# Attentional factorization machine on eight cores: the first group of samples gathered and multiplied as two streams of 64

## The chip, the cores and the metric

The kernel runs on the eight cores of one Trainium2 chip. Each core takes an eighth of the batch, 512 samples, and no core talks to another. The metric is the time of the slowest core on the device in microseconds (us). Each core has its engines: TensorE (PE), VectorE (DVE), ScalarE (ACT), GpSimd (POOL) and SyncE (SP), which run their own instruction streams and meet at semaphores.

## What is computed

```python
linear_part = jnp.sum(lin_table[x], axis=1)
embd = V_table[x]                                  # [4096, 40, 64]
pw = embd[:, :, None, :] * embd[:, None, :, :]     # all pairs of fields
h = relu(einsum('bijk,ka->bija', pw, W1) + b1)
scores = einsum('bija,ao->bijo', h, W2) + b2
probs = softmax(scores, axis=2)
weighted_embd = sum(sum(probs * pw, axis=2), axis=1)
return sigmoid(linear_part + weighted_embd @ Wf + bf)[:, 0]
```

`x` is 4096 samples by 40 fields, each an index into a table of 100000 rows; K is 64, everything is float32. Since a pair (i, j) and a pair (j, i) have the same product, the kernel scores 820 pairs of 40 fields and mirrors them.

## The kernel before

A core has two groups of 256 samples. A group is two halves of 128: the half is the upper or lower 64 partitions of the transposed embeddings, the 128 samples are columns. The 128 rows of one gather (L342, an indirect DMA that POOL issues) are one field of 128 samples of one half; a field takes two gathers, and a block of four fields takes eight, so that a group has ten blocks and 80 gathers. At most two gathers are in flight (`FLIGHT`), and between two of them POOL either fills a scratch tile (L340, `filled`, 128x256) or copies a square (below).

PE turns a block (four transposes, L368) into a PSUM bank, ACT copies it to `et` in SBUF (L444). DVE multiplies pairs (L556): for field f it takes fields 0 to f from `et` and field f itself, in the first group from the PSUM bank (`et,ps` in the profile), in the second from `et`, and writes 128 columns per pair into the ring `prod` of six units. A unit is 8 pairs, 1024 columns, for both halves at once; there are 205 of them, 102.5 for each group. For each unit PE makes the hidden layer (`hidden`, L398), ACT applies the ReLU (`hid`, L528), and PE reduces it with w2 (`scores`, L411), two units of one after two of the other. Scores gather in a PSUM bank for a block of 32 units (`BLOCKS`), are staged, transposed (L372) and copied to `seq` (L460), from where POOL copies them run by run into the full table `square` (L312 and L313, two copies for each field). DVE then does the softmax in steps, and the weighted sum comes from Gram matrices that PE makes from `et` (L386, eleven parts of up to twelve samples, L377).

The order on PE is written out in tables of units. `FIELDS_AT[g][i]` is the unit before which block i of group g is turned, `PARTS_AT` and `GRAM_AT` do the same for the Gram parts; PE waits there if the gathers have not landed. `SQUARES_AT` lists the gathers of the second group behind which POOL copies one square. Gathers of a group count from 0 to 79. Everything else runs as its semaphores let it.

Of the kernel before, what the change touches and what calls it, by code (L numbers as in the profile page):

```python
# [12 lines left out]
P = 128  # L13
# [6 lines left out]

UNIT = 2 * FPC

SEGMENT = UNIT
# [39 lines left out]
def attentional_fm(nc, x_idx, lin_first, lin_last, W1, b1, W2, b2, Wf, bf, sorting, out):  # L63
# [14 lines left out]
    GRAM_PARTS = [(b, min(GRAM_ROWS, P - b)) for b in range(0, P, GRAM_ROWS)]  # L78
# [12 lines left out]
    for g, f, a, n, q in RUNS:  # L91
        while n:
            m = min(n, SEGMENT - q % SEGMENT)
            SEGMENTS.append((g, f, a, m, q))
            a, n, q = a + m, n - m, q + m

    BASE = [sum(BLOCKS[:n]) for n in range(NB + 1)]
# [4 lines left out]
    with ExitStack() as ctx:  # L102
# [16 lines left out]
        idx = sb("idx", [P, G, FH], I32)  # L119
# [5 lines left out]
        seq = sb("seq", [P, HALVES, LASTQ])  # L125
# [10 lines left out]
        linp = sb("linp", [P, G, HALVES, NET])  # L136
        inter = sb("inter", [P, G * HALVES])
# [12 lines left out]
        idx_loaded = [sem(f"idx_loaded{g}") for g in range(G)]  # L150
# [7 lines left out]
        lin_done = sem("lin_done")  # L158
        prod_ready = sem("prod_ready")
# [25 lines left out]
        EVENTS += [(PARTS_AT[g][n], ("part", g, n)) for g in range(G) for n in range(len(GRAM_PARTS))]  # L185
# [21 lines left out]
        def read_by_products(use):  # L207
# [4 lines left out]
            return len([s for s in SEGMENTS if s[0] == 0 and s[1] // FPC <= TURNS[before][2]])  # L212
# [9 lines left out]
        def segment_with(q):  # L222
            return 1 + max(n for n, s in enumerate(SEGMENTS) if s[4] <= q)
# [56 lines left out]

        def squares_until(n):

            rectangles = sum(BASE[m + 1] > RECT for m in range(n + 1) if m < NB - 1)
            return len([r for r in SQUARES if r[4] + r[3] <= UNIT * BASE[n + 1]]) + rectangles
# [20 lines left out]
        def _(pool):  # L305
            def square_run(run):
                g, f, a, n, q = run

                pool.wait_ge(emptied, done("block", block_of((q + n - 1) // UNIT)))

                if n > 1:
                    nc.gpsimd.tensor_copy(square[:, g, :, a:f, f], seq[:, :, q:q + n - 1])  # L312
# [43 lines left out]
        def _(pe):  # L356
# [73 lines left out]
            for u in range(scored, NU):  # L430
                scores(u)
# [250 lines left out]
```

## Time and profile before

| | us |
|---|---|
| median of 3 runs (lowest, highest) | 441.98 (441.39, 442.72) |
| the profiled execution | 440.16 |
| its span on the slowest core, core 3 | 437.6 |
| spans of the eight cores | 432.1 to 437.6 |
| PE busy | 377.4 (86%) |
| DVE busy | 291.3 (67%) |
| ACT busy | 282.7 (65%) |
| POOL busy | 243.4 (56%) |

The span is from the first to the last instruction; the 2.6 us between it and the execution's time lie around it. In the trace an instruction of a group stands with its line, engine, operation and the tiles it writes and reads, `out<-in`; "idle before" is how long its engine did nothing ahead of it, and the name behind the arrow is what released it. PE's matmuls are pipelined, so a busy PE is not one at its peak. The transposes of a block stand as one row of four, the hidden layer of one unit as eight matmul records.

### The profile page before, as it was taken

Reading aid. Unit: us, or ns where it says so; the run is one execution under the profiler, and the core shown is the slowest. Engines: PE = TensorE matmul, PEld = TensorE weight load, DVE = VectorE, ACT = ScalarE, POOL = GpSimd, SP = SyncE. Lnnn points to the kernel's source line nnn. Section 1 sums busy time; section 2 is a strip of 40 time slices with the busy share of each in tenths; the row PEclk is TensorE's granted clock in tenths of the full one; section 3 lists DMA queues with packets and bytes.
Section 4 is the critical chain, followed back from the end, with each engine's and each line's share of the span. In section 5 each row is a group of like instructions: output and inputs, shape, how many; then the busy total and the mean of one; then the engine's idle time right before and its main releaser. Section 6 shows DMA issues by size and latency. Waiting matters only on the chain.

```text
span 437.6 us, 10670 instructions; the slowest of 8 cores (432.1 to 437.6 us)
## 1 busy us (share of the span) xinstructions
PE 377.4 (86%) x3681; PEld 129.0 (29%) x3681; DVE 291.3 (67%) x353; ACT 282.7 (65%) x329; POOL 243.4 (56%) x447
## 2 busy tenths in 40 slices
PE   0223599999999999999999999999999999999930
PEld 0010122222212222222222222666535674332210
DVE  0231575698777777877888877433859964539975
ACT  1012356767777876778777877766688766678641
POOL 5777767777667777876789877782015000030310
PEclk9997889999999999999999999999999999999985
DMA  3111011111111110111000000000000000000000
GB/s 32 21 22 21 19 20 23 21 23 18 20 20 21 22 24 18 22 21 21 17 15 15 17 20 20 17 14 3 1 1 3 2 3 1 2 1 0 1 1 0
DMA packets 6538, 6.18 MB, mean 14 GB/s; under 512 B 3796, under 2 KB 3928, under 8 KB 6488
## 3 DMA queue, kind: packets, MB, share of 16 engines
q0 software_dynamic: 5120, 5.34, 6.8%
q8 instruction: 31, 0.51, 0.5%
q1 hardware_dynamic: 1368, 0.19, 0.3%
q14 instruction: 19, 0.16, 0.1%
HBM read 5.51 MB, written 0.00 MB: 13 GB/s over the span
## 4 chain that ended last, share of the span: by engine, by line
PE 79%; POOL 7%; issue 6%; DVE 5%; DMA 2%; ACT 1%; POOLq 0%; DVEq 0%; ACTq 0%
PE ps L398 43%; PE ps L411 21%; PE ps L386 9%; POOL raw L342 6%; PE ps L377 3%; PE ps L368 3%; POOL filled L340 2%; DVE prod L556 1%; PE ps L372 1%; DVE num L590 1%; DMA raw<-lin_first,idx 1%; DMA raw<-lin_last,idx 1%; DVE square L582 1%; DVE mx L580 0%; DVE square L587 0%
## 5 line engine op out<-in xcount | busy, mean ns | idle before, releaser
L528 ACT ACTIVATE hid<-ps,b_col 128x1024 f32<-128x1024 f32 x205 | 223.3, 1113 | 85.0 <-PE ps L398 80.1
L398 PE MATMUL ps<-prod,w 64*64 64x512 f32 x1640 | 216.5, 618 | 7.0 <-DVE prod L556 5.1
L556 DVE TENSOR_TENSOR prod<-et 128x1024 f32<-128x1024 f32 (+7 forms) x137 | 126.9, 961 | 54.3 <-PE ps L398 45.8
L556 DVE TENSOR_TENSOR prod<-et,ps 128x1024 f32<-128x1024 f32 (+7 forms) x138 | 122.9, 942 | 34.4 <-PE ps L398 22.7
L411 PE MATMUL ps<-hid,w_slot 128*32 128x512 f32 x820 | 111.0, 610 | 0.1
L342 POOL DMA_INDIRECT raw<-lin_first,idx x80 | 81.1, 1014 | 26.4 <-issue 21.5
L342 POOL DMA_INDIRECT raw<-lin_last,idx x80 | 81.5, 1019 | 25.4 <-issue 22.5
L398 PEld LDWEIGHTS ps<-prod,w 64*64 64x64 f32 x1640 | 52.3, 134 | 115.1 <-issue 111.3
L312 POOL COPY square<-seq 128x2 f32<-128x2 f32 (+34 forms) x77 | 24.1, 313 | 84.8 <-ACT seq L460 84.6
L340 POOL MEMSET filled<- 128x256 f32 x114 | 36.3, 318 | 17.8 <-issue 6.4
L386 PEld LDWEIGHTS ps<-scaled,et 64*40 64x40 f32 x1024 | 40.3, 159 | 16.2 <-issue 16.2
L368 PE MATMUL ps<-ident,raw 128*128 128x128 f32 x80 | 14.8, 315 | 34.1 <-DMA raw<-lin_last,idx 34.1
L386 PE MATMUL ps<-scaled,et 64*40 64x40 f32 x1024 | 42.7, 249 | 0.8 <-issue 0.7
L411 PEld LDWEIGHTS ps<-hid,w_slot 128*32 128x32 f32 x820 | 16.5, 108 | 85.5 <-issue 85.4
L444 ACT COPY et<-ps 128x512 f32<-128x512 f32 x20 | 11.7, 586 | 33.2 <-PE ps L368 19.7
L368 PEld LDWEIGHTS ps<-ident,raw 128*128 128x128 f32 x80 | 9.6, 155 | 51.6 <-issue 51.6
L313 POOL COPY square<-seq 128x2 f32<-128x2 f32 (+19 forms) x80 | 23.7, 297 | 0.0
L539 DVE TENSOR_REDUCE linp<-raw 128x2 f32<-128x8 f32 x20 | 3.2, 161 | 29.3 <-DMA raw<-lin_last,idx 29.3
L472 ACT COPY gram<-ps 104x480 f32<-104x480 f32 (+1 forms) x22 | 12.0, 547 | 14.5 <-PE ps L386 14.2
L322 POOL COPY square<-seq 128x88 f32<-128x88 f32 (+2 forms) x6 | 4.7, 784 | 19.3 <-ACT seq L460 19.3
L482 ACT ACTIVATE scaled<-et,wf_col 128x480 f32<-128x480 f32 (+1 forms) x22 | 14.8, 674 | 0.0
L377 PEld LDWEIGHTS ps<-ident,gram 104*128 104x128 f32 x80 | 10.4, 201 | 14.0 <-issue 14.0
(38 smaller groups left out, 99.1 us busy)
## 6 DMA issues: line engine op xcount, KB each, us to landing
raw<-lin_first,idx POOLq DMA_INDIRECT x80
raw<-lin_last,idx POOLq DMA_INDIRECT x80
idx<-x_idx SPq DMA_DIRECT2D x2, 40.0 KB, 2.4
ident<-sorting SPq DMA_DIRECT2D x1, 64.0 KB
w<-W SPq DMA_DIRECT2D x2, 16.0 KB
b_col<-b SPq DMA_DIRECT2D x2, 0.2 KB
w_col<-W SPq DMA_DIRECT2D x2, 0.2 KB
wf_col<-Wf SPq DMA_DIRECT2D x2, 0.2 KB
```

The lines of the kernel that those rows point to most:

```text
L312: nc.gpsimd.tensor_copy(square[:, g, :, a:f, f], seq[:, :, q:q + n - 1])
L313: nc.gpsimd.tensor_copy(square[:, g, :, f, a:f + 1], seq[:, :, q:q + n]).then_inc(squared, 1)
L340: nc.gpsimd.memset(filled[:], 0.0).then_inc(fills, 1)
L342: nc.gpsimd.indirect_dma_start(out=raw[:, r // HALVES, ROW * (r % HALVES):ROW * (r % HALVES + 1)], out_offset=None, in_=(lin_first, lin_la ...
L368: mm = nc.tensor.transpose(ps[:, bank, P * j:P * (j + 1)], raw[:, FPC * i + j, 1:1 + HALVES * K], ident[:])
L377: mm = nc.tensor.transpose(ps[:, bank, P * j:P * j + GP], gram[0:GP, FPC * i + j:P * F:F], ident[0:GP, 0:GP])
L386: mm = nc.tensor.matmul(ps[K * h:K * h + F, bank, F * r:F * (r + 1)], et[half, g, b + r:F * P:P], scaled[half, n % 2, :, r], start=True, s ...
L398: mm = nc.tensor.matmul(ps[K * xy:K * (xy + 1), 2 * (u % 2) + h, :], w1[half, :], prod[half, u % RING, BANK * xy:BANK * (xy + 1)], start=T ...
L411: mm = nc.tensor.matmul(ps[32 * c:32 * c + 32, SCORE_BANKS[n % 2], :], w2_slot[:, 32 * t:32 * t + 32], hid[:, u % HRING, BANK * h:BANK * ( ...
L482: nc.scalar.activation(scaled[:, n % 2, :, 0:rows], et[:, g, :].rearrange("p (f b) -> p f b", b=P)[:, :, b:b + rows], ACT.Identity, scale= ...
L528: nc.scalar.activation(hid[:, u % HRING, :], z, ACT.Relu, bias=b1_col[:, 0:1]).then_inc(hid_ready, 1)
L556: ins = nc.vector.tensor_tensor(ring[:, at:at + P * n].rearrange("p (n c) -> p n c", c=P), et[:, g, P * a:P * (a + n)].rearrange("p (n c) ...
```

## The change

The first group runs as two streams of 64 samples. `idx` gets three index tables instead of two. For stream 0, partitions 0 to 63 hold the indices of samples 0 to 63 and partitions 64 to 127 those of the same samples moved by one field, so one gather brings two fields; stream 1 does it for samples 64 to 127. A block of eight gathers holds eight fields of one stream. Work is counted in cells of 64 columns: a unit is still 1024 columns, now 16 pairs of 64 in the first group and 8 pairs of 128 in the second, which is otherwise as before. Stream 0 covers units 0 to 51.25, stream 1 those to 102.5.

With it go: more and smaller products in the first group (177 instead of 138), a Gram part table for it with twelve parts, a copy of scores by stream and half of the partitions (four instructions for each), and the linear terms, which sit on 128 partitions for two fields of 64 samples and are added up by a matmul with the folded identity at the end. The tables `FIELDS_AT[0]`, `PARTS_AT[0]` and `SQUARES_AT` are new. `SQUARES_AT` has 37 entries instead of 38.

```diff
@@
-SEGMENT = UNIT
+CELL = 64
+CELLS = UNIT * P // CELL
+STREAMS = ((0, 1), (0, 1), (1, 2))
+SEGMENT = CELLS
@@
-FIELDS_AT = ((0, 1, 3, 7, 15, 24, 32, 44, 58, 74), (90, 98, 100, 106, 111, 120, 130, 140, 151, 158))
-PARTS_AT = (tuple(range(146, 157)), tuple(range(167, 178)))
+FIELDS_AT = ((0, 2, 8, 18, 32, 46, 50, 55, 63, 78), (90, 98, 100, 106, 111, 120, 130, 140, 151, 158))
+PARTS_AT = (tuple(range(145, 157)), tuple(range(167, 178)))
@@
-SQUARES_AT = tuple(range(2, 24)) + tuple(range(27, 36)) + tuple(range(50, 57))
+SQUARES_AT = tuple(range(8, 27)) + tuple(range(44, 62))
@@
-            for g in range(G):
-                sp.dma_start(idx[:, g, :], x_idx[g]).then_inc(idx_loaded[g], 16)
+            sp.dma_start(idx[0:CELL, 0, :], x_idx[0, 0:CELL, :]).then_inc(idx_loaded[0], 16)
+            sp.dma_start(idx[0:CELL, 1, :], x_idx[0, CELL:P, :]).then_inc(idx_loaded[1], 16)
+            sp.dma_start(idx[CELL:P, 1, 0:FH - HALVES], x_idx[0, CELL:P, HALVES:FH]).then_inc(idx_loaded[1], 16)
+            sp.dma_start(idx[:, 2, :], x_idx[1]).then_inc(idx_loaded[2], 16)
@@
+                    k, h = divmod(r, HALVES)
+                    stream, column = (2, r) if g else (2 * k // F, 2 * HALVES * (k % (F // 2)) + h)
@@
-                        in_offset=bass.IndirectOffsetOnAxis(ap=idx[:, g, r:r + 1], axis=0)).then_inc(
+                        in_offset=bass.IndirectOffsetOnAxis(ap=idx[:, stream, column:column + 1], axis=0)).then_inc(
@@
+            pe.wait_ge(lin_summed, 1)
+            for stream in range(2):
+                mm = nc.tensor.matmul(ps[CELL * stream:CELL * (stream + 1), 3, 0:HALVES], fold[:],
+                                      lin_cells[:, HALVES * stream:HALVES * (stream + 1)], start=True, stop=True)
+            mm.then_inc(lin_folded, 1)
             for use in events_at(NU):
                 turn(use)
@@
+                        for h in range(HALVES):
+                            to = seq[here, h, at:at + cells].rearrange("p (t v r e) -> p e t v r", v=4, r=FPC, e=2)
+                            for e in range(2):
+                                ins = nc.scalar.activation(to[:, e], src[CELL * e:CELL * (e + 1), h, first:until],
+                                                           ACT.Identity, bias=b2_col[here, 0:1])
@@
+            act.dma_start(idx[CELL:P, 0, 0:FH - HALVES], x_idx[0, 0:CELL, HALVES:FH]).then_inc(idx_loaded[0], 16)
@@
-                field = et[:, g, P * f:P * (f + 1)]
+                field = et[:, g, first + wide * f:first + wide * (f + 1)]
                 if g == 0:
-                    field = ps[:, bank_of(("fields", 0, f // FPC)), P * (f % FPC):P * (f % FPC + 1)]
+                    field = ps[:, bank_of(("fields", 0, field_block(stream, f))), wide * (f % UNIT):wide * (f % UNIT + 1)]
@@
                 if step[1:] == (len(PARTS) - 1, "max"):
+                    dve.wait_ge(lin_folded, 1)
+                    nc.vector.tensor_copy(linear[:, 0:HALVES], ps[:, 3, 0:HALVES]).then_inc(linear_ready, 1)
```

How PE's stream begins, before (`raw` is a block of gathered fields that is turned, `prod` a unit of products, four matmuls for a unit, `hid` a unit's hidden layer):

```order
L368 MATMUL ps<-ident,raw 128x128 x4
L398 MATMUL ps<-prod,w 64x512 x4
L368 MATMUL ps<-ident,raw 128x128 x4
L398 MATMUL ps<-prod,w 64x512 x8
L368 MATMUL ps<-ident,raw 128x128 x4
L398 MATMUL ps<-prod,w 64x512 x4
L411 MATMUL ps<-hid,w_slot 32x512 x4
L398 MATMUL ps<-prod,w 64x512 x8
L411 MATMUL ps<-hid,w_slot 32x512 x4
L398 MATMUL ps<-prod,w 64x512 x4
L368 MATMUL ps<-ident,raw 128x128 x4
```

And the same engine and place after the change:

```order
L414 MATMUL ps<-ident,raw 128x128 x4
L446 MATMUL ps<-prod,w 64x512 x8
L414 MATMUL ps<-ident,raw 128x128 x4
L446 MATMUL ps<-prod,w 64x512 x8
L459 MATMUL ps<-hid,w_slot 32x512 x4
L446 MATMUL ps<-prod,w 64x512 x8
L459 MATMUL ps<-hid,w_slot 32x512 x4
L446 MATMUL ps<-prod,w 64x512 x8
L459 MATMUL ps<-hid,w_slot 32x512 x4
L414 MATMUL ps<-ident,raw 128x128 x4
```

Two units instead of one stand behind block 0, and six instead of two between blocks 1 and 2.

POOL's stream behind gather 44 of the second group, before (the last number of a copy is the number of pairs that it moves, for both halves):

```order
L342 DMA raw<-lin_first,idx 128x65
L340 MEMSET filled 128x256
L342 DMA raw<-lin_last,idx 128x65
L340 MEMSET filled 128x256
L342 DMA raw<-lin_first,idx 128x65
L340 MEMSET filled 128x256
L342 DMA raw<-lin_last,idx 128x65
L340 MEMSET filled 128x256
```

And the same engine and place after the change:

```order
L388 DMA raw<-lin_first,idx 128x65
L352 COPY square<-seq 128x2x19
L353 COPY square<-seq 128x2x20
L388 DMA raw<-lin_last,idx 128x65
L352 COPY square<-seq 128x2x20
L353 COPY square<-seq 128x2x21
L388 DMA raw<-lin_first,idx 128x65
L352 COPY square<-seq 128x2x21
L353 COPY square<-seq 128x2x22
```

Where memsets stood behind gathers 44 to 49, two copies stand; this goes on to gather 61, where before it began at 50 and ended at 56.

## Rows read from the trace of the kernel before

**Rows 1.** The page, part 2, 40 slices of 10.9 us: busy tenths, granted TensorE clock.
```profile
PE   0223599999999999999999999999999999999930
...
PEclk9997889999999999999999999999999999999985
```

**Rows 2.** Timeline of PE: start us, us, instructions, idle before and releaser.
```profile
41.21 1.09 PE L368 MATMUL ps<-ident,raw 128*128 128x128 f32 x4 [6.71 <-DMA raw<-lin_last,idx]
...
54.62 1.09 PE L368 MATMUL ps<-ident,raw 128*128 128x128 f32 x4 [5.04 <-DMA raw<-lin_last,idx]
55.64 1.99 PE L398 MATMUL ps<-prod,w 64*64 64x512 f32 x8
...
59.15 1.95 PE L398 MATMUL ps<-prod,w 64*64 64x512 f32 x16
...
62.02 1.95 PE L398 MATMUL ps<-prod,w 64*64 64x512 f32 x16
...
69.67 1.09 PE L398 MATMUL ps<-prod,w 64*64 64x512 f32 x8
```

**Rows 3.** The same view, turns of the second group at units 120, 130 and 140.
```profile
235.19 0.66 PE L368 MATMUL ps<-ident,raw 128*128 128x128 f32 x4
...
250.14 0.66 PE L368 MATMUL ps<-ident,raw 128*128 128x128 f32 x4
...
265.84 0.66 PE L368 MATMUL ps<-ident,raw 128*128 128x128 f32 x4
```

**Rows 4.** Timeline of POOL: gather 8, a memset, gathers 48, 56, 58 and 64 of the second group.
```profile
12.44 0.94 POOL L342 DMA_INDIRECT raw<-lin_last,idx  x1 [0.27 <-issue]
...
206.11 0.33 POOL L340 MEMSET filled<- 128x256 f32 x1
...
220.93 0.95 POOL L342 DMA_INDIRECT raw<-lin_last,idx  x1 [0.17 <-issue]
...
238.59 1.77 POOL L342 DMA_INDIRECT raw<-lin_last,idx  x1 [0.16 <-issue]
...
244.87 1.37 POOL L342 DMA_INDIRECT raw<-lin_last,idx  x1 [0.16 <-issue]
...
256.34 1.28 POOL L342 DMA_INDIRECT raw<-lin_last,idx  x1 [0.37 <-issue]
```

**Rows 5.** Timeline of DVE: first gather block landed, first products after block 2.
```profile
14.99 0.17 DVE L539 TENSOR_REDUCE linp<-raw 128x2 f32<-128x8 f32 x1 [3.63 <-DMA raw<-lin_last,idx]
...
43.08 6.27 DVE L556 TENSOR_TENSOR prod<-et,ps 128x512 f32<-128x512 f32 x9 [1.78 <-issue]
```

**Rows 6.** Windows, the gathers alone: us, POOL busy (x instructions), PEclk, DMA share, GB/s.
```profile
137.31:205.04 67.73, 38.66 (x40) 1.00 0.11 21
205.04:226.06 21.02, 11.70 (x10) 1.00 0.09 17
226.06:244.87 18.81, 9.34 (x7) 1.00 0.08 15
```

**Rows 7.** Timeline of DVE where the products pass to the second group.
```profile
198.95 1.77 DVE L556 TENSOR_TENSOR prod<-et 128x128 f32<-128x128 f32 x5
```

**Rows 8.** Timeline of POOL, a square copied late; then L312 alone, 175 to 205 us.
```profile
234.17 0.85 POOL L312 COPY square<-seq 128x68 f32<-128x68 f32 x1
...
L312 POOL COPY square<-seq x11: 265/288/304, 175.8 to 197.4; 128x40 f32<-128x40 f32 x1, 128x42 f32<-128x42 f32 x1, 128x44 f32<-128x44 f32 x1, 128x46 f32<-128x46 f32 x1
```

**Rows 9.** Groups by line and form: times, busy us, mean ns, idle before.
```profile
L556 DVE TENSOR_TENSOR prod<-et,ps 128x1024 f32<-128x1024 f32 x70 | 83.7, 1218 | 18.7 <-PE ps L398 17.4 <-issue 0.9
...
L460 ACT ACTIVATE seq<-ps,b_col 128x256 f32<-128x256 f32 x10 | 4.2, 477 | 0.0
...
L556 DVE TENSOR_TENSOR prod<-et,ps 128x128 f32<-128x128 f32 x10 | 2.8, 283 | 2.7 <-issue 1.7 <-PE ps L398 1.0
```

**Rows 10.** Timeline of DVE: the first maximum over squares.
```profile
307.19 0.98 DVE L580 TENSOR_REDUCE mx<-square 128x20 f32<-128x800 f32 x1
```

**Rows 11.** Timeline of PE near the end, the last turn.
```profile
420.50 0.63 PE L372 MATMUL ps<-ident,stage 128*128 128x128 f32 x4 [0.88 <-ACT stage L490]
```

More of the change, by code:

```diff
@@ L77, in attentional_fm @@
     GP = K * (HALVES - 1) + F
[L78 removed]
+    GRAM_PARTS = ([(b + c, min(GRAM_ROWS, CELL - c)) for b in range(0, P, CELL) for c in range(0, CELL, GRAM_ROWS)],
+                  [(b, min(GRAM_ROWS, P - b)) for b in range(0, P, GRAM_ROWS)])
+    FIRST_PART = (0, len(GRAM_PARTS[0]))
     assert GRAM_ROWS * F <= BANK
@@ L90, in attentional_fm @@
     SEGMENTS = []
[L91 to L95, printed above, removed]
+    cell = 0
+    for stream, (g, width) in enumerate(STREAMS):
+        for f, a, n in runs_of(g, F):
+            while n:
+                m = min(n, (SEGMENT - cell % SEGMENT) // width)
+                SEGMENTS.append((stream, f, a, m, cell))
+                a, n, cell = a + m, n - m, cell + width * m
+    assert cell == CELLS * NU
+    STARTS = (0, PAIRS, 2 * PAIRS)
+    LEAD, GAP = 20, 28
     BASE = [sum(BLOCKS[:n]) for n in range(NB + 1)]
@@ L149, in attentional_fm @@
         slot_ready = sem("slot_ready")
-        idx_loaded = [sem(f"idx_loaded{g}") for g in range(G)]
+        idx_loaded = [sem(f"idx_loaded{i}") for i in range(len(STREAMS))]
         landed_free = [sem(f"landed_free{i}") for i in range(FREE)]
@@ L184, in attentional_fm @@
         EVENTS += [(turn_of_batch(n), ("block", n)) for n in range(NB)]
-        EVENTS += [(PARTS_AT[g][n], ("part", g, n)) for g in range(G) for n in range(len(GRAM_PARTS))]
+        EVENTS += [(PARTS_AT[g][n], ("part", g, n)) for g in range(G) for n in range(len(GRAM_PARTS[g]))]
         EVENTS += [(GRAM_AT[g][i], ("gram", g, i)) for g in range(G) for i in range(NET)]
@@ L211, in read_by_products, with field_block @@
                 return 0
-            return len([s for s in SEGMENTS if s[0] == 0 and s[1] // FPC <= TURNS[before][2]])
+            return len([s for s in SEGMENTS if STREAMS[s[0]][0] == 0 and field_block(s[0], s[1]) <= TURNS[before][2]])
+        def field_block(stream, f):
+            return f // FPC if stream == 2 else NET // 2 * stream + f // (2 * FPC)
         def block_of(u):
@@ L320, in square_rectangle @@
                 for h in range(HALVES):
-                    pairs = seq[:, h, UNIT * first:UNIT * end].rearrange("p (i j) -> p i j", j=UNIT)
+                    pairs = seq[:, h, seq_at(UNIT * first):seq_at(UNIT * end)].rearrange("p (i j) -> p i j", j=UNIT)
                     nc.gpsimd.tensor_copy(square[:, 1, h, rows, EARLY:F], pairs)
@@ L503, in before @@
                 for g in range(G):
-                    for n in range(len(GRAM_PARTS)):
+                    for n in range(len(GRAM_PARTS[g])):
                         if PARTS_AT[g][n] - 1 == u:
@@ L543, in product @@
             def product(number):
-                g, f, a, n, q = SEGMENTS[number]
-                dve.wait_ge(emptied, done("fields", g, max(f, a + n - 1) // FPC))
-                u = q // UNIT
-                end = (q + n - 1) // UNIT
+                stream, f, a, n, cell = SEGMENTS[number]
+                g, width = STREAMS[stream]
+                dve.wait_ge(emptied, done("fields", g, field_block(stream, max(f, a + n - 1))))
+                end = (cell + width * n - 1) // CELLS
                 if end >= RING:
@@ L622, in _ @@
             for number in range(len(SEGMENTS)):
-                g, f, a, n, q = SEGMENTS[number]
-                while summed < G * NET and summed <= NET * g + max(f, a + n - 1) // FPC:
+                stream, f, a, n, cell = SEGMENTS[number]
+                g, width = STREAMS[stream]
+                while summed < G * NET and summed <= NET * g + field_block(stream, max(f, a + n - 1)):
                     linear_part(*divmod(summed, NET))
```

111 lines of the change are left out of this document (74 added, 37 removed).

## The prediction

> **What bounds the kernel now.** I read the page's busy slices first. TensorE (PE) is at 2, 2, 3 and 5 tenths in slices 2 to 5 and at 9 from slice 6 to slice 38 [rows 1]; so there are two stretches with something to win, the first 55 us and the last 20, and in between only PE's own work counts. The timeline of PE's start says what it waits for: the transposes of field blocks 0 to 3 of the first group are all held by a gather that lands, block 2 at 41.21 and block 3 at 54.62 us; unit 15, behind the transposes of block 4, starts at 69.67 with no wait named [rows 2]. Gathers thus set a beat of 13.4 us per block of eight, and a block gives PE less than that: pairs 11 to 36, which block 1 opens, are 3.25 units. After 69 us a pair of units takes 2.87 us of PE when nothing comes between (59.15 to 62.02) [rows 2], 1.435 us each.
>
> The question I then asked is who is late next if PE runs ahead. That is not in the shares of the page, since POOL is only half busy. I laid the gathers of the second group beside the PE turns that need them. PE takes blocks 5, 6 and 7 (before units 120, 130 and 140) at 235.19, 250.14 and 265.84 us [rows 3]. The last gathers of these blocks are issued at 220.93, 238.59 and 256.34 [rows 4]; a gather lands 2.55 us after its issue (12.44 to 14.99) [rows 4, 5], a little more where its issue is stretched. PE's slack is therefore 11.7, 9.0 and 6.9 us. It shrinks: PE nearly catches the gathers at unit 140. Blocks 8 and 9 have more, since the Gram parts slow PE's walk through units 146 to 156.
>
> **Why the gathers slow down.** The windows give POOL's pace [rows 6]: 40 gathers in 67.73 us before 205.04, 1.69 us a step; then 10 in 21.02 us, 2.10 a step; then, with a square copied after each, 7 in 18.81, 2.69 a step. The change of pace falls six microseconds after VectorE (DVE) takes its first product whose two inputs are both SBUF (198.95) instead of one in PSUM [rows 7]. Single rows agree: the issue of a gather, 0.94 us at 12.44, takes 1.77 at 238.59, and the first copy of a square, 0.29 us in the middle of eleven, takes 0.85, while the memset between gathers, which reads nothing, stays at 0.33 [rows 4, 8]. So a POOL instruction that reads SBUF is held up by these products; a step with a square has three such instructions, one with a memset has one.
>
> The Trainium skill states this as a lock (page "SBUF — State Buffer", section "SBUF: two separate sides"): a GpSimd instruction that reads SBUF and a DVE instruction with two SBUF inputs shut each other out for the whole instruction. By that rule the length of a copy hardly matters and its number does. The memset at 0.33 us agrees.
>
> **What the change does, part by part.**
> 1. Start. A gather of 128 rows now brings two fields of 64 samples, so block 0 opens 36 pairs of 64 columns, 2.25 units, block 1 brings it to 8.5, then 18.75, 33 and 51.25, all of stream 0, then 53.5, 59.75, 70, 84.25 and 102.5. Gathers, their number and their beat stay. PE runs units 0 and 1 after block 0, units 2 to 7 after block 1 (six units, 8.6 us and the low clock, inside the 13.4 us beat), and waits for block 2 at 41.2 us as now, but at unit 8 rather than 3. DVE can write from 43.08 [rows 5], PE has unit 8 at about 43.9. Units 8 to 17 cost 10 x 1.435 = 14.4 us and some 1.5 at the low clock that the rows after a wait show (four transposes 1.09 us against 0.66, eight products 1.99 against 1.09 [rows 2, 3], 1.3 us together and a little in the next), so unit 18 comes at 59.8, when block 3 has landed (54.4). Its transposes, the copy and the first product add 2.3: 62.1. Now unit 15 is at 69.67, unit 18 at 69.7 + 3 x 1.435 = 74.0. The gain at the start is 11.9 us. The idx loads are split over two queues; they are as large as before, and landed for the first gather at 3.79 us.
> 2. DVE in the first group. 177 products in place of 138 with the same columns. From 1.22 us for 1024 columns and 0.28 for 128 [rows 9] a product costs 0.15 us and 1.04 ns a column; 39 more are 5.9 us over 102.5 units, 1.32 a unit against PE's 1.435. DVE stays ahead and the ring of six covers it. If that cover went it would cost its overhang, at most the 3 us of blocks 8 and 9.
> 3. ScalarE. The score blocks of the first group leave PSUM in 4, 8, 4 and 6 instructions, not 2 each, of 0.48 us or less [rows 9], about 1 to 2 us more at each of them; hidden results can be late behind that and PE waits perhaps 1 us over all. I take the gain at unit 98 as **11 us**. That is a term with little weight, as the next step shows.
> 4. POOL, the step that decides. Squares of the first group can only be filled once stream 1's pairs are scored, so they move: 19 short ones at gathers 8 to 26 and 18 at gathers 44 to 61 of the second group, where there were 31 before gather 36 and 7 at 50 to 56. And the locked stretch starts 11 us sooner, at 194, near gather 33. Gather 32 was issued 8 steps before 205.04, at 191.5 [rows 6]; with 8 squares fewer ahead of it (each a little cheaper than a memset) say 191.9. Then 1.69 + 11 x 2.10: gather 44 at 216.7.
>    A step with a square: between 2.10 (a memset's step) and 3.14 (the mean of the last two of the seven, 238.59 to 244.87 [rows 4]). I take 2.60, just under the mean of 2.69, because the moved squares are 38 to 72 elements where the seven were 62 to 76.
>    Block 5: gather 47 at 216.7 + 3 x 2.60 = 224.5, landed 227.1; PE is there at 235.19 - 11 = 224.2: short 2.9 us. While PE waits DVE stops too and POOL is free, which gives back about a quarter (2.60 falls to about 1.7 for the part of the wait after the ring is full): wait 2.2. Block 6: gather 55 at 223.8 + 8 x 2.60 = 244.6, landed 247.2, PE at 241.3: short 5.9, wait 4.4. Block 7: gather 63 at 243.1 + 7 x 2.60 + 2.10 = 263.4, landed 266.0, PE at 261.4: short 4.5, wait 3.4. Sum of waits 10.0. PE is at unit 140 at 264.8 against 265.84: **1.0 us of the 11 is left**.
> 5. After unit 140. Gathers 64 to 79 run 7 us later than now (256.34 to 263.4) and land by 298 for a turn at 314; the squares behind them, some forty short copies, move by the same 7 us, to about 305, and the first maximum that needs them stands at 307.19 [rows 10]. Covered, barely; a microsecond more would push products, which the ring hides. One more Gram part (12 of at most 12 rows, not 11) has no more matmuls.
> 6. End. PE gets two small matmuls between the last scores and the last turn, in the 0.88 us in which it waits for the staged scores [rows 11]: nothing. DVE gets one copy of 128x2 from PSUM in its unbroken tail; the nearest row is the 0.17 us sum that leaves 128x2 [rows 5], with the gap to the next 0.3 us. The added sum lies before waits for ScalarE's exponential.
>
> Sum: 437.6 - 1.0 + 0.3 = 436.9 us of span, 439.5 for that execution (440.16 now). The median now is 441.98; less 0.7 it is **441.3 us**.
>
> **Rivals.**
> - Given back (the forecast). For it: the slack of 6.9 us at block 7 is smaller than the 11 us gained before any gather is later. Own range 438 to 445, for steps of 2.38 to 2.85 us and, at the upper end, a cold restart: after 5.0 us of waiting PE's first two groups took 1.3 us longer [rows 2, 3]; after waits of 3 to 4 us I take nothing. The sum moves 1.4 us for each 0.1 us of that step.
> - Cheap squares. If a locked square costs what a memset's step does, 2.10, the waits are 1.0, 1.4 and 0.8 us, 7.8 us stay, 434.5. For it: short copies; against it: the seven steps measured, 2.69 in the mean [rows 6].
> - No late gather at all: 441.98 - 11 + 0.3 = 431.3. It would need gathers that keep 1.69 us though DVE's products come sooner.
> - Slower: the locked squares, twice and a half as many, cost 3.1 us a step as the last two did. Waits 3.3, 7.4 and 6.0 us make 16.7 against 11 gained: 5.7 lost, 448.0. It decides from 2.67 us a step upwards, and 2.69 is the measured mean, so this side is near. By the skill's lock rule, which counts reading instructions and not elements, the step would be 2.69 and the sum 442.6.
> - The start gains less than 11 us. That costs nothing down to about 1 us, as the gathers decide.
>
> **How the numbers follow.** Given back 0.50, cheap squares 0.20, no late gather 0.07, slower 0.18, and 0.05 for other losses on the slow side. A measurement here tells 0.3% (1.3 us) from no change. Of the forecast's half I put 0.15 below 440.65, 0.22 within and 0.13 above 443.3. Faster 0.15 + 0.20 + 0.07 = 0.42; same 0.24; slower 0.34. The range takes all of the first two and the near part of the slow case: 433.5 to 447.5.
>
> **What would show it.** In the changed kernel PE should start block 2 at about 41.2 us and wait for no landing again in the first group; unit 18's turn near 60. The second group's blocks 5, 6 and 7 should show PE's transposes released by a gather, 2 to 4 us each, and block 7's turn near 265. POOL's step from gather 44 to 61 should be about 2.6. If no transpose of the second group waits, the step on POOL is wrong; if block 2 of the first group comes later, the step on the start is. It would be wrong as a whole if PE's waits came from ScalarE or DVE in the first group.

## The result, and the profile after

| | before | after |
|---|---|---|
| median of 4 runs each (lowest, highest), us | 441.69 (441.29, 442.72) | 446.97 (446.25, 448.2) |
| the profiled execution, us | 440.16 | 447.47 |
| spans of the eight cores in it, us | 432.1 to 437.6 | 438.1 to 445.8 |

The changed kernel is slower: the ratio is 1.012 (95% interval 1.0083 to 1.0157). The forecast of 441.3 us, no loss, was wrong. The time lies inside the stated range (433.5 to 447.5), at its upper end, and nearest to the rival "slower", 448.0.

The page of the kernel after, of core 1: 40 slices of 11.1 us (PE, granted clock, POOL), then the shares of the chain that ended last.

```profile
PE   0329989889999899999969699899999999999930
...
POOL 5777776776677677778699997778006000030310
PEclk9968899999999899999998999999999999999995
...
PE 36%; POOL 30%; issue 19%; DMA 10%; DVE 3%; ACT 2%; POOLq 1%; DVEq 0%; ACTq 0%
```

Against [rows 1] PE reaches 9 tenths in the fourth slice instead of the sixth, some 22 us sooner. But it now has a 6 in slices 21 and 23, about 222 to 256 us, where it had 9; POOL is at 9 in slices 21 to 24 and the clock shows an 8 in slice 22. POOL and its DMAs are 40% of the chain that ended last: gathers now decide.

PE's turns on core 3, the core of all rows of before (start us, us, instructions, idle before and releaser). L414 is a block's turn; L446, L459, L418 are the hidden layer, the scores and a turn of staged scores.

```profile
43.44 0.66 PE L414 MATMUL ps<-ident,raw 128*128 128x128 f32 x4
...
60.72 0.66 PE L414 MATMUL ps<-ident,raw 128*128 128x128 f32 x4
...
83.80 0.65 PE L414 MATMUL ps<-ident,raw 128*128 128x128 f32 x4
...
195.16 0.66 PE L414 MATMUL ps<-ident,raw 128*128 128x128 f32 x4
...
231.57 0.63 PE L414 MATMUL ps<-ident,raw 128*128 128x128 f32 x4 [0.74 <-DMA raw<-lin_last,idx]
...
251.84 1.09 PE L414 MATMUL ps<-ident,raw 128*128 128x128 f32 x4 [5.28 <-DMA raw<-lin_last,idx]
252.85 1.99 PE L446 MATMUL ps<-prod,w 64*64 64x512 f32 x8
254.77 1.11 PE L418 MATMUL ps<-ident,stage 128*128 128x128 f32 x4
...
270.06 0.66 PE L414 MATMUL ps<-ident,raw 128*128 128x128 f32 x4
```

These are the turns at units 8, 18, 32, 98, 120, 130 and 140. The turns of units 120, 130 and 140 stood at 235.19, 250.14 and 265.84 [rows 3]. The first two are now released by a gather, the second after 5.28 us. Behind it PE's transposes take 1.09 and 1.11 us instead of 0.66 and 0.63, and from 251.84 to 255.81 us the granted clock is 0.50, the lower of its two levels (1.2 of 2.4 GHz). All eight cores wait for gathers here; the waits at units 120, 130 and 140 sum to between 6.0 and 8.9 us on a core.

The kernel before on the same core, then the kernel after, from the turn at unit 32 to that at unit 98; columns are us, busy us (x instructions) of PE, PEld, DVE, ACT, POOL, then PEclk, DMA share, GB/s.

```profile
96.22:199.89 103.67, 101.52 (x824) 24.34 (x820) 81.86 (x91) 76.50 (x78) 78.18 (x151) 1.00 0.11 21
```

```profile
83.80:195.16 111.36, 103.75 (x832) 24.97 (x828) 85.36 (x123) 80.08 (x88) 80.62 (x145) 1.00 0.12 21
```

And what PE waited for in that stretch of the kernel after (us in total, times, longest):

```profile
PE ps L446 <- DVE prod L631: 3.5, 6, 1.6
PE ps L446 <- issue: 2.1, 2, 1.2
PE ps L418 <- ACT stage L562: 1.1, 1, 1.1
PE ps L418 <- issue: 0.6, 1, 0.6
```

PE's idle time, the stretch less its busy time, is 7.6 us where it was 2.2, all of it before a locked product or a late gather exists. Two more block turns fall into the stretch (1.2 us). So the lead of 12.4 us at unit 32 is 4.7 at unit 98. The eight cores' median turn at unit 98 is 5.1 us earlier than before (191.3 against 196.5).

POOL on core 3, gathers 44 to 47 of the second group ([rows 4] counts from 1: what it calls gathers 48, 56, 58 and 64 are gathers 47, 55, 57 and 63 here and in the prediction):

```profile
219.41 1.18 POOL L388 DMA_INDIRECT raw<-lin_first,idx  x1 [0.16 <-issue]
220.60 1.23 POOL L352 COPY square<-seq 128x38 f32<-128x38 f32 x1
221.74 0.67 POOL L353 COPY square<-seq 128x40 f32<-128x40 f32 x1
222.56 1.30 POOL L388 DMA_INDIRECT raw<-lin_last,idx  x1 [0.15 <-issue]
...
228.82 0.97 POOL L388 DMA_INDIRECT raw<-lin_last,idx  x1 [0.15 <-issue]
```

Three steps take 9.41 us, 3.14 each. No core has dearer ones: the same three take 2.76 to 2.94 us each on the other seven. On core 3 the eighteen steps with a square, gathers 44 to 62, average 2.55, since those made while PE waits and products pause are cheaper (1.5 to 1.7). A copy of 38 elements takes 1.23 us where one of 128x40 to 128x46 took 0.27 to 0.30 outside the locked stretch [rows 8].

The last stretch on core 3, PE from unit 100 to unit 140, after (the same columns; before it was 61.34 us long, PE busy 61.34, clock 1.00):

```profile
199.37:270.06 70.69, 63.75 (x508) 16.64 (x504) 49.96 (x61) 49.18 (x55) 61.41 (x79) 0.95 0.09 15
```

It is 9.35 us longer for the same 508 matmuls: 6.0 are the two waits, 2.4 are matmuls that run longer at the low clock (63.75 less 61.34), 0.9 smaller gaps. So core 3 is 4.2 us behind at unit 140 (270.06 against 265.84) and 5.0 at the end (442.6 against 437.6).

Core 3 lost least; the spans of the other seven cores grew by 5.9 to 10.0 us. It was not an ordinary core in the kernel before: its stretch from unit 32 to unit 98 took 103.7 us there where five of the other cores took 99.3 to 99.8, so PE came late to the turns of the second group and the gathers had got ahead. On an ordinary core there was hardly any slack at unit 140. The kernel before, PE and POOL of core 4, then PE of core 5:

```profile
262.18 0.66 PE L368 MATMUL ps<-ident,raw 128*128 128x128 f32 x4
```

```profile
258.46 1.25 POOL L342 DMA_INDIRECT raw<-lin_last,idx  x1 [0.17 <-issue]
```

```profile
246.78 0.63 PE L368 MATMUL ps<-ident,raw 128*128 128x128 f32 x4 [0.79 <-DMA raw<-lin_last,idx]
263.33 0.63 PE L368 MATMUL ps<-ident,raw 128*128 128x128 f32 x4 [0.80 <-DMA raw<-lin_last,idx]
```

With 2.55 us from issue to landing core 4 had 1.2 us of slack at unit 140 where core 3 had 6.9. Cores 2 and 6 had as little and core 1 had 2.5; cores 0, 5 and 7 waited already, at units 130 and 140.

### The profile page after: what moved, and what is told of

Same layout as the page of the kernel before. It is cut to its first block, busy times and chain, and to the rows that moved or that the text cites. A ratio compares the mean times of both kernels' runs of the same rounds, so it can differ in the third digit from the quotient of the medians.

```text
span 445.8 us, 10825 instructions; the slowest of 8 cores (438.1 to 445.8 us)
## 1 busy us (share of the span) xinstructions
PE 382.2 (86%) x3685; PEld 129.8 (29%) x3685; DVE 292.9 (66%) x395; ACT 287.9 (65%) x345; POOL 251.7 (56%) x448
## 4 chain that ended last, share of the span: by engine, by line
PE 36%; POOL 30%; issue 19%; DMA 10%; DVE 3%; ACT 2%; POOLq 1%; DVEq 0%; ACTq 0%
POOL raw L388 20%; PE ps L446 15%; PE ps L434 9%; PE ps L459 8%; POOL filled L386 6%; DMA raw<-lin_last,idx 5%; DMA raw<-lin_first,idx 4%; PE ps L423 3%; POOL square L352 2%; POOL square L353 2%; ACT hid L601 1%; PE ps L414 1%; DVE square L657 1%; DVE num L665 1%; DVE mx L655 0%
## 5 line engine op out<-in xcount | busy, mean ns | idle before, releaser
L446 PE MATMUL ps<-prod,w 64*64 64x512 f32 x1640 | 219.3, 626 | 16.3 <-DVE prod L631 7.5
L631 DVE TENSOR_TENSOR prod<-et,ps 128x1024 f32<-128x1024 f32 (+14 forms) x177 | 123.9, 767 | 41.2 <-PE ps L446 16.7
L459 PE MATMUL ps<-hid,w_slot 128*32 128x512 f32 x820 | 112.4, 617 | 0.1
L446 PEld LDWEIGHTS ps<-prod,w 64*64 64x64 f32 x1640 | 52.9, 136 | 126.9 <-issue 123.4
L352 POOL COPY square<-seq 128x2 f32<-128x2 f32 (+34 forms) x77 | 30.5, 396 | 81.0 <-ACT seq L523 80.8
L459 PEld LDWEIGHTS ps<-hid,w_slot 128*32 128x32 f32 x820 | 16.5, 108 | 86.3 <-issue 86.2
L414 PE MATMUL ps<-ident,raw 128*128 128x128 f32 x80 | 13.9, 300 | 28.9 <-DMA raw<-lin_last,idx 28.9
L498 ACT COPY et<-ps 128x512 f32<-128x512 f32 x20 | 11.7, 583 | 24.3 <-issue 14.3
L353 POOL COPY square<-seq 128x2 f32<-128x2 f32 (+19 forms) x80 | 25.6, 321 | 0.0
L543 ACT COPY gram<-ps 104x480 f32<-104x480 f32 (+2 forms) x23 | 12.2, 529 | 15.7 <-PE ps L434 15.5
L414 PEld LDWEIGHTS ps<-ident,raw 128*128 128x128 f32 x80 | 9.0, 148 | 45.6 <-issue 45.6
L555 ACT ACTIVATE scaled<-et,wf_col 128x480 f32<-128x480 f32 (+2 forms) x23 | 15.1, 656 | 0.0
L660 DVE TENSOR_REDUCE den<-square 128x20 f32<-128x800 f32 (+3 forms) x8 | 7.9, 984 | 9.2 <-ACT square L568 9.2
```

What stands on the lines that cost most here:

```text
L352: nc.gpsimd.tensor_copy(square[:, g, :, a:f, f], seq[:, :, at:at + n - 1])
L353: nc.gpsimd.tensor_copy(square[:, g, :, f, a:f + 1], seq[:, :, at:at + n]).then_inc(squared, 1)
L414: mm = nc.tensor.transpose(ps[:, bank, P * j:P * (j + 1)], raw[:, FPC * i + j, 1:1 + HALVES * K], ident[:])
L446: mm = nc.tensor.matmul(ps[K * xy:K * (xy + 1), 2 * (u % 2) + h, :], w1[half, :], prod[half, u % RING, BANK * xy:BANK * (xy + 1)], start=T ...
L459: mm = nc.tensor.matmul(ps[32 * c:32 * c + 32, SCORE_BANKS[n % 2], :], w2_slot[:, 32 * t:32 * t + 32], hid[:, u % HRING, BANK * h:BANK * ( ...
L555: nc.scalar.activation(scaled[:, n % 2, :, 0:rows], fields[:, :, b % wide:b % wide + rows], ACT.Identity, scale=wf_col[:, 0:1]).then_inc(s ...
```

## The experiments

All but the last ran on one chip, in three batches, each with the kernel before beside it. On that chip core 5 ends some 7 us after the others in the kernel before too, and sets the time. So the table also gives the span of cores 0 to 3, the median of the four in each run and then over the runs: it shows what a kernel does to an ordinary core, while the ratio is what the metric shows. "us" are medians over the same runs as the ratio; e7 rests on two runs and e11 on four, and in e12 the slow core is among cores 0 to 3.

| run | this / before, us | ratio (95%) | cores 0 to 3, this / before |
|---|---|---|---|
| e5 after, again | 447.9 / 442.1 | 1.0128 (1.0085, 1.0171) | 437.3 / 432.6 |
| e4 before, squares of after | 446.8 / 442.0 | 1.0095 (1.0056, 1.0135) | 437.5 / 432.4 |
| e1 after, squares late | 444.6 / 442.0 | 1.0038 (0.9995, 1.0081) | 430.8 / 432.4 |
| e2 after, turns late | 443.4 / 442.0 | 1.0022 (0.9964, 1.0079) | 431.9 / 432.4 |
| e3 after, both | 442.6 / 442.0 | 0.9996 (0.9953, 1.0039) | 427.5 / 432.4 |
| e6 before, both | 443.8 / 442.1 | 1.0038 (0.9994, 1.0082) | 431.5 / 432.6 |
| e7 before, both inputs SBUF | 472.4 / 442.1 | 1.0679 (1.0589, 1.077) | 466.8 / 432.6 |
| e8 e3, emptying spread | 440.8 / 442.1 | 0.9967 (0.9918, 1.0017) | 426.4 / 432.6 |
| e9 after, one input PSUM | 445.0 / 442.2 | 1.0057 (1.0001, 1.0113) | 427.2 / 432.6 |
| e10 e9, emptying spread | 442.9 / 442.2 | 1.0008 (0.9963, 1.0053) | 425.9 / 432.6 |
| e11 before, one input PSUM | 446.6 / 442.2 | 1.0127 (1.0045, 1.0209) | 431.8 / 432.6 |
| e12 e10 again, other chip | 440.1 / 442.5 | 0.9947 (0.991, 0.9984) | 429.9 / 435.4 |

**The change again, on this chip (e5), no edit.**

> The changed kernel itself, timed again beside the experiments, since its page and theirs come from different chips and single cores differ by some microseconds. Theory A: about 1.012 of the kernel before, spans 5 us longer on the median core, PE waiting 3 to 5 us for blocks 5 and 6 of the second group on every core.

As expected: ratio 1.0128, the same loss; cores 0 to 3 lose 4.7 us. Seven cores wait 2.8 to 7.1 us in sum for blocks 5 to 7. Core 5 waits for none of them: its lead is already gone at unit 98, which it reaches at 203.6 us, where in e11, whose first group is that of the kernel before, it does so at 204.2. The gathers alone on core 3, from gather 44 to 63 (us, POOL busy, PEclk, DMA share, GB/s):

```profile
216.56:262.55 45.99, 21.96 (x19) 0.93 0.08 15
```

19 steps of 2.42 us, PE's waits included, in which products pause and POOL is free; the clock is 0.93 where [rows 6] has 1.00. The turn of core 3 at unit 140 is at 265.3 us after waits of 3.7, 0.8 and 2.0.

**Only the squares' table, in the kernel before (e4).**

```diff
-SQUARES_AT = tuple(range(2, 24)) + tuple(range(27, 36)) + tuple(range(50, 57))
+SQUARES_AT = tuple(range(8, 27)) + tuple(range(44, 62))
```

> The kernel before with the changed kernel's SQUARES_AT (18 squares behind gathers 44 to 61, 19 behind 8 to 26) and nothing else. Theory A: gather 63 is issued 5 to 7 us later (261 to 263 instead of 256.3 on the core of the page), which PE's slack of 6.9 us takes up but for the slower cores: 441.7 to 443.5. If squares cost nothing beside the products from SBUF, gather 63 is issued when it was and the time stays within 0.5 us of 441.7.

Timeline of PE on core 3, the turns at units 120, 130 and 140:

```profile
231.21 0.66 PE L368 MATMUL ps<-ident,raw 128*128 128x128 f32 x4
251.46 1.08 PE L368 MATMUL ps<-ident,raw 128*128 128x128 f32 x4 [5.22 <-DMA raw<-lin_last,idx]
268.77 0.66 PE L368 MATMUL ps<-ident,raw 128*128 128x128 f32 x4
```

The expectation was too low: gather 63 is issued at 263.3 to 265.5 us on cores 0 to 3 (261 to 263 expected), and 446.8 us stand where 441.7 to 443.5 were expected. Cores 0 to 3 lose 5.1 us, as much as the whole change costs them, without any early start. Each of them waits 3.7 to 5.2 us in one go at unit 130 or 140. The expectation had counted on the slack of 6.9 us, which only core 3 of the first profile had. The table of squares is by itself enough for the whole loss on these cores, and in e5 the early start of the streams gives nothing back.

**Squares later, turns later, both (e1, e2, e3), in the kernel after.**

```diff
-SQUARES_AT = tuple(range(8, 27)) + tuple(range(44, 62))
+SQUARES_AT = tuple(range(8, 27)) + tuple(range(62, 80))
```

> The changed kernel, with the 18 squares of gathers 44 to 61 of the second group put behind gathers 62 to 79. If the late gathers set the time (theory A), gathers 44 to 62 fall from 2.5 us a step to about 2.1, gather 63 is issued near 260 instead of 267, PE waits less than 2 us before units 120 to 140, and the time falls from 447.0 to about 440 to 441. If the loss is made in the first group or at the end (theory B: ScalarE's longer emptying, the fold, the start), the time stays within 1 us of 447.

```diff
-(90, 98, 100, 106, 111, 120, 130, 140, 151, 158))
+(90, 98, 100, 106, 112, 122, 133, 146, 151, 158))
```

> The changed kernel, with blocks 4 to 7 of the second group turned before units 112, 122, 133 and 146 instead of 111, 120, 130 and 140; every block is still turned before DVE needs it with a full ring. Theory A: PE asks later, by 3 to 9 us, so the waits of 0.7 to 5 us before blocks 5 and 6 shrink to about 2 and the restart at a low clock goes; block 7 is no bound. The time falls to about 440 to 442. Theory B: no change. A third case: DVE, which needs the block 6 units earlier than PE, waits instead, and the time falls by under 2 us.

> The changed kernel with both edits, the squares behind gathers 62 to 79 and the turns before units 112, 122, 133 and 146. Theory A: no transposes of the second group wait, PE keeps the 4 to 5 us that it is ahead at unit 98, and the time is 437 to 438, below the kernel before (441.7). Theory B: 447.

Either takes cores 0 to 3 from 437.3 to 431 or 432 us; both together give 427.5, 4.9 under the kernel before, and on cores 0 to 3 no turn of the second group waits any more. With only the squares moved (e1) the four cores still wait: three of them 0.5 to 0.7 us at each of three blocks, core 1 3.1 us at one, since gathers in the locked stretch take 2.0 us a step with memsets too. These drops on cores 0 to 3 are as large as was expected of the time. The time of the slowest core does not show them: it is 444.6, 443.4 and 442.6 us where 440 to 441, 440 to 442 and 437 to 438 were expected, since core 5 sets it (440.8 in e3, against 440.1 in the kernel before).

**The same room for the kernel before (e6).**

```diff
-(90, 98, 100, 106, 111, 120, 130, 140, 151, 158))
+(90, 98, 100, 106, 112, 122, 133, 146, 151, 158))
-SQUARES_AT = tuple(range(2, 24)) + tuple(range(27, 36)) + tuple(range(50, 57))
+SQUARES_AT = tuple(range(2, 24)) + tuple(range(27, 36)) + tuple(range(64, 71))
```

> The kernel before with its last seven squares behind gathers 64 to 70 instead of 50 to 56 and blocks 4 to 7 of the second group turned before units 112, 122, 133 and 146. Theory A: in the kernel before PE hardly waits for a gather of the second group, so there is nothing to win: spans within 1 us of the kernel before (ratio 0.998 to 1.002). If the late turns or the moved squares help by themselves, apart from the streams, it is faster by 3 us or more, like the changed kernel with both.

1.1 us on cores 0 to 3, and a ratio that is not told from 1. Of the 4.9 us of e3 the tables thus make about 1 and the streams about 4.0 (427.5 against 431.5); the two tables of squares are not the same, so this is a rough split.

**Where the lead goes between units 32 and 98 (e8).** In e3 ACT empties a block of scores in eight instructions at once. Timeline of ACT, then of PE, on core 3 of e3:

```profile
139.48 3.17 ACT L530 ACTIVATE seq<-ps,b_col 64x160 f32<-64x160 f32 x8
```

```profile
144.04 1.09 PE L446 MATMUL ps<-prod,w 64*64 64x512 f32 x8 [2.04 <-ACT hid L601]
145.06 1.52 PE L459 MATMUL ps<-hid,w_slot 128*32 128x512 f32 x8
```

The burst of 3.17 us keeps the ReLU back, PE waits 2.04 and its scores then take 1.52 us instead of 1.07. e8 hands out these instructions two at a time behind each unit's ReLU:

```diff
+            def some_moves(count):
+                for _ in range(min(count, len(moves))):
+                    to, src, bias = moves.pop(0)
+                    ins = nc.scalar.activation(to, src, ACT.Identity, bias=bias)
+                    if not moves:
+                        ins.then_inc(emptied, 1)
...
-                                ins = nc.scalar.activation(to[:, e], src[CELL * e:CELL * (e + 1), h, first:until],
-                                                           ACT.Identity, bias=b2_col[here, 0:1])
-                    ins.then_inc(emptied, 1)
+                                moves.append((to[:, e], src[CELL * e:CELL * (e + 1), h, first:until], b2_col[here, 0:1]))
+                    some_moves(2)
...
+                some_moves(len(moves) if events_at(u) else 2)
```

> The changed kernel with late squares, late turns and ScalarE's emptying of the score blocks spread: two of the 4, 8, 4 and 6 instructions per unit instead of all in a row. If these bursts cost the start's gain, PE's waits for hid after units 35, 67, 99 and 131 go (2.0 us and a restart at units 67 to 69 alone), unit 98 comes 3 to 5 us earlier than with the bursts and the median span falls by as much, to about 423 to 425. If the first group is bound by DVE or by the turns at the edge of a block, unit 98 moves by under 1 us.

On core 3 the turn of unit 98 comes at 186.9 us instead of 189.1 and units 63 to 78 take 24.3 instead of 27.4; 3 to 5 us were expected at unit 98. At the end little more than 1 us of it is left (426.4 against 427.5 on cores 0 to 3, where 423 to 425 were expected): block 5 waits for its gather again, 2.1 to 3.3 us on three of the four cores and 0.4 on core 1. A gain ahead of the gathers is given back at the gathers, a second time.

**The price of a product with two SBUF inputs (e7), in the kernel before.** The first group's products take their second input from `et` as the second group's do:

```diff
-                if g == 0:
-                    field = ps[:, bank_of(("fields", 0, f // FPC)), P * (f % FPC):P * (f % FPC + 1)]
```

> The kernel before with one edit: the products of the first group take their second input from et in SBUF too, as those of the second group do, instead of from PSUM. If products with two SBUF inputs hold up POOL, the gathers of the first group, none of which has a square behind it, go from 1.69 us to about 2.0 to 2.1 us a step, some gathers take 1.1 to 1.8 us to issue instead of 0.95, the memsets stay at 0.33, and the last gather of the first group is issued near 150 to 160 us instead of 135. If the slow pace of the second group has another cause, the first group keeps 1.69 and 135. The time grows by 5 to 20 us in the first case.

Cores 0 to 3 go from 432.6 to 466.8 us, 34 where 5 to 20 were expected. The first group alone would not make that: its gathers, with memsets between them, go at 1.86 us a step from gather 10 to 79 instead of 1.72 (2.0 to 2.1 were expected), and the last is issued at 145.3 us instead of 135.5. The larger part comes behind it, where squares are copied beside such products; PE then waits for gathers of the second group for 22.6 us on core 3. Three views of core 3 of this kernel: the timeline of POOL early in the second group; the group of one kind of gathers (times, busy us, mean ns, idle before); the window from gather 0 to 24 of the second group, the gathers alone:

```profile
166.86 1.78 POOL L342 DMA_INDIRECT raw<-lin_last,idx  x1 [0.15 <-issue]
168.64 0.22 POOL L312 COPY square<-seq 128x14 f32<-128x14 f32 x1
168.78 1.25 POOL L313 COPY square<-seq 128x16 f32<-128x16 f32 x1
170.18 1.78 POOL L342 DMA_INDIRECT raw<-lin_first,idx  x1 [0.15 <-DMA raw<-lin_last,idx]
171.96 0.96 POOL L312 COPY square<-seq 128x16 f32<-128x16 f32 x1
```

```profile
L342 POOL DMA_INDIRECT raw<-lin_first,idx x80 | 95.2, 1190 | 23.4 <-issue 19.2 <-DMA idx<-x_idx 3.1 <-DMA raw<-lin_last,idx 0.3
```

```profile
146.93:208.74 61.81, 28.79 (x25) 1.00 0.08 15
```

The window holds 24 steps of 2.58 us, with squares of 2 to 44 elements, where the kernel before went at 1.70. The two copies of 16 elements take 1.25 and 0.96 us, others beside them 0.22 to 0.43. Squares of 62 to 76 elements had cost 2.69 a step [rows 6]. So the price hangs on how many POOL instructions read SBUF while such products run, and hardly on how many elements they move.

**The lock taken away and nothing else (e9).** The second group's products of fields 0 to 23 take their second input from the PSUM bank where the block was turned, as the first group's do; PE waits longer before it writes that bank again.

```diff
+IN_BANK = 24
...
+                elif f < IN_BANK and a <= f:
+                    field = ps[:, bank_of(("fields", 1, f // FPC)), P * (f % FPC):P * (f % FPC + 1)]
```

> The changed kernel with one edit, its squares and turns as they are: while fields 0 to 23 of the second group are made into products with the fields below them (units 102.5 to 140), the second input comes from the PSUM bank, as in the first group, and not from et in SBUF. Theory A, in the form that products with two SBUF inputs hold up POOL: gathers 33 to 63 of the second group go back to about 1.7 us a step with or without a square, gather 63 is issued near 245 to 248 instead of 265, no turn waits for a gather, and the time falls from 1.012 of the kernel before to 0.985 to 0.99. If the squares are slow by themselves, gathers 44 to 61 stay at 2.4 us a step and the time at 1.01.

POOL on core 3 from gather 44, and its gathers from 44 to 63:

```profile
213.75 0.95 POOL L394 DMA_INDIRECT raw<-lin_first,idx  x1 [0.24 <-issue]
214.70 0.26 POOL L358 COPY square<-seq 128x38 f32<-128x38 f32 x1
214.86 0.21 POOL L359 COPY square<-seq 128x40 f32<-128x40 f32 x1
215.42 0.97 POOL L394 DMA_INDIRECT raw<-lin_last,idx  x1 [0.35 <-issue]
```

```profile
213.75:247.99 34.24, 18.38 (x19) 1.00 0.11 21
```

The same copy of 38 elements takes 0.26 us, not 1.23, a step with a square 1.80 us, not 2.42; on core 3 no turn waits and the clock stays at 1.00 (the longest wait on cores 0 to 3 is 0.3), and cores 0 to 3 end at 427.2, 10.1 us before e5. Squares and turns stand where the change put them. This settles the cause of the loss on cores 0 to 3: the pace of the gathers beside products with two SBUF inputs. The slowest core does not follow. 0.985 to 0.99 was expected and 1.0057 measured, since core 5 ends at 443.1 us, later than in e3 (440.8); the section on the hardware shows where.

**PSUM with the spread emptying (e10), and the same edit of the kernel before (e11).** e10 is e9 with the diff of e8, e11 the kernel before with that of e9.

> The changed kernel with products from PSUM up to unit 140 and ScalarE's emptying of the score blocks spread over units, squares and turns as in the changed kernel. Both losses gone: median span of an undisturbed die 422 to 424 against 432.5 of the kernel before, ratio 0.975 to 0.985.

> The kernel before with the products of the second group from PSUM up to unit 140. Theory A: gather 63 is issued 10 us earlier (near 246), but PE waited for none of these gathers, so the time stays within 1 us of the kernel before. If DVE's products themselves were held up by POOL, it is faster by 2 us or more.

e10: 425.9 us on cores 0 to 3, the best of all, but short of the 422 to 424 expected, and the ratio is 1.0008 where 0.975 to 0.985 was expected; unit 98 on core 3 is at 185.5, and block 5 waits 1.5 to 1.9 us. e11: gather 63 is issued at 245.9 on core 3 instead of 256.3 and 0.8 us is won on cores 0 to 3 (431.8 against 432.6), since PE waited there for hardly anything in the kernel before. So the edit by itself does not make the 10.1 us of e9; faster gathers pay only together with a PE that runs ahead. On the slowest core it is a loss, which was not expected: the ratio is 1.0127 (1.0045 to 1.0209), as core 5 ends at 444.3 us instead of 439.6.

**The best on another chip (e12), no edit to e10, five rounds.**

> The same kernel as e10 (products from PSUM up to unit 140, spread emptying), timed in five rounds, since core 5 of the chip of e10 ends 8 to 16 us after the others in every kernel and hid what the other cores gained. On a chip without such a core: 0.98 to 0.985 of the kernel before. On the same one: 0.995 to 1.003, and 425 to 426.5 us on the median core of the die of cores 0 to 3 against 432.5.

Ratio 0.9947 (0.991 to 0.9984): the streams with both repairs beat the kernel before, by 2.4 us on the slowest core and 5.5 on cores 0 to 3. Here too one core is slow, core 1, and 0.995 to 1.003 was expected for that case. How much the streams alone would give on this chip was not measured.

## Why the prediction failed, point by point

- **Start (step 1): right in size.** Unit 18's turn was put at 59.8 us and stands at 60.72 on core 3, and the lead at unit 32 is 12.4 us, 11.2 without the two turns that PE still has to do: the 11.9 of the forecast. The turn of unit 8 is at 43.44, not 41.2, and no wait is named. One detail was wrong: the split index loads landed later. The first gather is issued at 4.1 to 5.7 us instead of 3.7 to 3.9. Gather 0 of the second group is at 139.30 on core 3 instead of 137.31; the first gather explains 0.5 us of that, and in e5 it is at 136.84.
- **DVE (2) and ScalarE (3): mis-sized.** "PE waits perhaps 1 us over all" measures 5.4 (idle 7.6 against 2.2), 3.5 of the 7.6 for products, which the ring was to cover. The gain at unit 98 was put at 11 and is 4.7 to 5.1. That ACT's bursts are part of it is shown by e8 against e3, which wins 2.2 us at unit 98 on core 3 by spreading them; what makes the rest was not tried. The forecast called it "a term with little weight", because the gathers decide. For the kernel as it is that holds, as e8 gave such a gain back; for the sum it does not, since a lead of 11 can pay for waits and one of 5 cannot.
- **POOL (4): mechanism right, sizes wrong.** The lock begins at 194.60 (forecast 194). Blocks 5 and 6 wait for gathers on core 3, 0.74 and 5.28 us where 2.2 and 4.4 were forecast, and block 7 does not (forecast 3.4); on five of the other cores it waits 2.0 to 2.2 us. Gather 47 is at 228.82 (forecast 224.5). Of these 4.3 us 3.1 were there when the lock began, at gather 32 (195.01 against 191.9), and the three steps from gather 44 cost 3.14 each where 2.60 was taken "because the moved squares are 38 to 72 elements". That reason failed in e7: length hardly matters.
- **The slack of 6.9 us: read on one core.** In e5 core 3 has gather 44 at 216.56 (forecast 216.7), the three steps at 2.94, and unit 140 at 265.3, 0.5 us from the forecast of 264.8, and yet it ends at 435.8 us, 2.9 above that core's median in the kernel before there. For the forecast set its 264.8 against 265.84, the turn of the one core that was late anyway. On cores 2, 4 and 6 of the kernel before that turn is at 261.8 to 262.2 us, with 1.2 us of slack, so gathers that land at 266.0 as forecast are a loss of 4 us there. That loss alone would bring these cores to about 436.5 us (an estimate, 432.5 and 4), just under the 436.9 forecast for core 3; it left nothing over for gathers later than forecast. e4's expectation failed by the same slack.
- **The restart: missing.** The forecast priced none for waits of 3 to 4 us. On core 3 one wait of 5.28 us brought 2.4 us of longer matmuls; in e5 the clock from 216 to 263 us is 0.93. On core 3 the sum that gave "**1.0 us of the 11 is left**" came out at 4.2 us behind: 5.9 less lead at unit 100, 4.0 less waiting, 2.4 of slow matmuls and 0.9 of small gaps. On core 1, now the slowest, the lead at unit 98 is 4.0, the waits are 7.6 and the same matmuls take 3.7 longer (65.05 against 61.31 us): it is 8.2 behind at unit 140. This sum at unit 140 is the step that failed. An undisturbed lead would not have saved it alone, since the turn of unit 130 starts when gather 55 lands.
- **After unit 140, and the end (5, 6): right.** From unit 140 to the end core 3 takes 172.5 us, before 171.8.
- **The rivals.** "Slower", 448.0 us by 16.7 us of waits against a gain of 11, came nearest, but its sum was not what happened: the waits were half of it or less, and so was the gain. That its time was near is luck. What it had nearly right is the price of a square while PE keeps running, 3.1 (2.8 to 3.1 on the eight cores). "Cheap squares" falls by these steps, e4 and e7. "No late gather" is what e9 made true, and there cores 0 to 3 won 5.4 us, not 11.

The Trainium skill (page "SBUF — State Buffer", section "SBUF: two separate sides") says that a GpSimd instruction reading SBUF and a VectorE instruction with two SBUF inputs hold each other off for a whole instruction. By that rule instructions are to be counted and not elements; e7 and e9 agree (steps with squares of 2 to 44 elements at 2.58 us, of 62 to 76 at 2.69; a copy of 38 elements at 1.23 with the lock and 0.26 without).

## What to carry to other kernels

A gain on an engine that others feed is worth no more than the slack of the feeder; before an early start is counted, move the feeder's own table with it, and count the feeder's instructions that a conflict slows, whatever their size. Read the slack on several cores, not on the slowest alone: here it was 6.9 us on that core and 2.5 or less on the others. Where GpSimd must issue gathers beside products on VectorE, one input of the products can stay in PSUM as long as the bank lives: here that took 10 us off an ordinary core, but it cost 4 to 5 us on a core that is slow with such products. When a lead is won early, sum PE's idle time stretch by stretch, since small waits at block edges (5 us here) and the slower matmuls behind each long wait eat it unseen.

## What the runs showed of the hardware that was not expected

- The conflict costs more than the rows of before let one read: in e7 the 80 gathers of one kind average 1.19 us instead of about 1.01, steps with a tiny square go from 1.70 to 2.58 us, and an ordinary core loses 34 us.
- With the index loads split into smaller ones over two queues the first gather, which waits for them, is issued 0.3 to 2.0 us later than behind one large load, core by core.
- One core of a chip can be slow by itself (core 5, core 1 on the other chip). In e9 it takes 36.1 us from unit 78 to 98 where core 3 takes 29.9; first core 5, then core 3 (columns as in the windows above):

```profile
168.80:204.90 36.10, 31.39 (x252) 7.32 (x248) 25.64 (x35) 23.94 (x24) 27.71 (x54) 1.00 0.11 22
```

```profile
158.70:188.60 29.90, 29.90 (x252) 7.60 (x248) 24.10 (x33) 22.41 (x23) 23.68 (x51) 1.00 0.11 22
```

  The clock is 1.00 on both, the matmuls are the same 252, and a product of 1024 columns takes 1.22 us on both; PE idles 4.7 us, 3.7 of them named for products, though DVE in its turn waits mostly for PE.

  The runs show when it is slow: while products take an input from PSUM. Core 5 from unit 44 to unit 98, in e11, where these products read PSUM, and in e7, where they read SBUF only:

```profile
116.77:204.22 87.45, 83.01 (x672) 19.71 (x668) 64.78 (x71) 61.52 (x62) 66.45 (x132) 1.00 0.11 21
```

```profile
123.94:204.64 80.70, 80.70 (x672) 20.66 (x668) 65.46 (x72) 60.78 (x62) 71.01 (x86) 1.00 0.08 15
```

  Core 3 takes 80.71 us for it in e11. From unit 98 to unit 140, where e5 reads SBUF, core 5 takes 67.4 us without a wait, just as core 3 does in e9; in e9, where it reads PSUM there too, it takes 71.4. That is where e9 and e11 lose on core 5 what they win elsewhere. Why only this core is slowed, and by what, stays open, and that it is not slowed with SBUF inputs in the first group rests on the one trace of e7. This kept the 5 us that e3 and e9 won on the other cores out of the metric.
